# Unit diagonal in A, an inverse without seeds, one square per output, A and M in one operation each

### What is the reference?

```python
xn = layernorm(x)                                   # x: (8, 256, 256)
# s: attention branch, per head, over 256 tokens
q, k, v = silu(conv4(xn @ W_qkv)); q, k = l2norm(q), l2norm(k)
beta = sigmoid(xn @ W_b); decay = exp(-exp(A_log) * softplus(xn @ W_a + dt_bias))
for t: state = state * decay
       delta = (v_t - k_t @ state) * beta;  state += outer(k_t, delta);  o_t = q_t @ state
y = o * silu(xn @ W_z);  y = y * rsqrt(mean(y*y) + 1e-6) * norm_w;  s = y @ W_out
# g: 8 experts, top 2 of softmax(gelu(xn @ rw1) @ rw2)
# term = gelu(xn @ w1[e] + b1[e]) @ w2[e] + b2[e] where chosen, else the bias-only value
out = x + s * silu(g)
```

### What was edited?

A32 now carries -A with an inclusive diagonal; GpSimd sets the diagonal to -1 with a select on A's result (before, it subtracted the diagonal from the decays ahead of A). The residual then needs no product with the identity. The first level of the inverse starts from a tile that already holds the identity, written once, into which a predicated copy puts the sub-diagonal entries, so no seed product precedes it. The squares of y are one activation with a sum on VectorE in place of four with accumulators; two small steps (the floor of the norms, the epsilon) move from VectorE to GpSimd. Signs are turned where -A is used. In the prologue the order of loads on GpSimd's queue changes, the first projections no longer wait for the output weights, and the first x_other is loaded there.

```diff
+def other_rows(sp, A, S, i, NT):
+
+    rows = A["x"].rearrange("(n p) h -> p n h", p=P)[:, NT * (i + 1):NT * (i + 2), :]
+    sp.dma_start(S["xo"][i % PAIR][:], rows).then_inc(S["s_xo"][i % PAIR], 16)
...
             # prologue, SyncE
+            other_rows(sp, A, S, 0, NT)
...
             # prologue, GpSimd
+            g.dma_start(S["eh"][:, 0], A["wexp"][0]).then_inc(S["s_ehd"][0], 16)
+            g.dma_start(S["fh"][:, 1], A["wattn"][1][:, 0:FW]).then_inc(S["s_fhd"][1], 16)
             g.dma_start(S["oh"][:, 0:2], A["wattn"][0:2, :, FW:HW].rearrange("h p w -> p h w")).then_inc(S["s_ohd"], 16)
-            g.dma_start(S["eh"][:, 0], A["wexp"][0]).then_inc(S["s_ehd"][0], 16)
             g.memset(S["accf"][:], 0.0).then_inc(s_cst, 1)
             g.memset(S["acca"][:], 0.0).then_inc(s_cst, 1)
-            g.memset(S["nP"][:].rearrange("p k u t -> p (k u t)").bitcast(F32), 0.0).then_inc(s_cst, 1)
-            g.dma_start(S["fh"][:, 1], A["wattn"][1][:, 0:FW]).then_inc(S["s_fhd"][1], 16)
+            g.memset(S["nP"][:, 1:].rearrange("p k u t -> p (k u t)").bitcast(F32), 0.0).then_inc(s_cst, 1)
             pool.wait_ge(S["s_raw"][0], 16)
             pool.wait_ge(S["s_fhd"][0], 16)
-            pool.wait_ge(S["s_ohd"], 16)
-            for k in range(HPARTS):
+            for k in range(FRONT):
                 low_half(g, S, "head", 0, k).then_inc(S["s_hlo"], 1)
             pool.wait_ge(S["s_raw"][1], 16)
...
             # prologue, VectorE
+            v.tensor_copy(S["nP"][:, 0], ident[:].unsqueeze(1).to_broadcast([P, 4, P]))
...
-            decay(v.tensor_scalar(S["ngin"][:], S["col"][:, :, 0:32], -1.0, None, ALU.mult))
+            decay(v.tensor_scalar(S["nbeta"][:], S["col"][:, :, 32:64], -1.0, None, ALU.mult))
...
             # main phase, SyncE
-                if x.j < NO:
-                    spare(sp, s_oT, x.j, PAIR)
-                    sp.dma_start(xo[x.q][:], A["x"].rearrange("(n p) h -> p n h", p=P)[:, NT * (x.j + 1):NT * (x.j + 2), :]) \
-                        .then_inc(s_xo[x.q], 16)
+                i = x.j + 1
+                if i < NO:
+                    spare(sp, s_oT, i, PAIR)
+                    other_rows(sp, A, S, i, NT)
...
             # main phase, GpSimd
-                    b = S["col"][:].rearrange("p n w -> p (n w)")[:, ch * 64 + 32 + 2 * x.j:ch * 64 + 34 + 2 * x.j]
+                    b = S["nbeta"][:].rearrange("p n w -> p (n w)")[:, ch * 32 + 2 * x.j:ch * 32 + 2 * x.j + 2]
                     ins = g.tensor_tensor(four(Ib)[:, :, ch], ident[:].unsqueeze(1).to_broadcast([P, 2, P]),
                                           b.unsqueeze(2).to_broadcast([P, 2, P]), ALU.mult)
                 ins.then_inc(s_Ib, 1)
 
-            def decays_strict(x):
-
-                ready(pool, s_E1b, x.j)
-                spare(pool, s_A, x.j)
-                g.tensor_tensor(Eb[:], E1b[:], Ib[:], ALU.subtract).then_inc(s_Eb, 1)
+            def unit_diagonal(x):
+
+                ready(pool, s_A, x.j)
+                spare(pool, s_Ah, x.j)
+                g.affine_select(out=A1[:], in_=A32[:], pattern=[[0, 4], [1, P]], compare_op=ALU.not_equal, fill=-1.0, base=0,
+                                channel_multiplier=-1).then_inc(s_A1, 1)
 
             def unit(x):
 
                 ready(pool, s_ssq, x.j)
                 spare(pool, s_qkn, x.j)
-                g.tensor_tensor(rn[:], ssq[:], S["half"][:], ALU.pow).then_inc(s_rn, 1)
+                g.tensor_scalar(sfl[:], ssq[:], 1e-24, None, ALU.max).then_inc(s_sfl, 1)
+                ready(pool, s_sfl, x.j)
+                g.tensor_tensor(rn[:], sfl[:], S["half"][:], ALU.pow).then_inc(s_rn, 1)
...
-                g.tensor_tensor(Al[x.q][:], A32[:], Ah[x.q][:], ALU.subtract).then_inc(s_Al, 1)
+                g.tensor_tensor(Al[x.q][:], A1[:], Ah[x.q][:], ALU.subtract).then_inc(s_Al, 1)
...
+                g.tensor_scalar(yme[:], ysum[:], 1e-6, None, ALU.add).then_inc(s_yme, 1)
+                ready(pool, s_yme, x.j)
...
+            pool.wait_ge(S["s_ohd"], 16)
+            for k in range(FRONT, HPARTS):
+                low_half(g, S, "head", 0, k).then_inc(s_hlo, 1)
...
-                at_lag(2, decays_strict)
+                at_lag(2, unit_diagonal)
...
             # main phase, ScalarE
-                ready(act, s_A, x.j)
+                ready(act, s_A1, x.j)
                 spare(act, s_rs[1], x.j, PAIR)
-                a.copy(Ah[x.q][:], A32[:]).then_inc(s_Ah, 1)
+                a.copy(Ah[x.q][:], A1[:]).then_inc(s_Ah, 1)
...
-                for n in range(4):
-                    ins = a.activation(ysq[:, n, :], y[x.q][:, n // 2, n % 2, :], ACT.Square, accum_out=ysum[:, n:n + 1])
-                ins.then_inc(s_ysq, 1)
+                a.activation(ysq[:], y[x.q][:].rearrange("p c v t -> p (c v) t"), ACT.Square, scale=P ** -0.5).then_inc(s_ysq, 1)
...
             # main phase, VectorE
-                v.tensor_reduce(ssq[:], sq[:], AX_X, ALU.add).then_inc(s_ssum, 1)
-
-            def norms_floor(x):
-
-                ready(dve, s_ssum, x.j)
-                v.tensor_scalar(ssq[:], ssq[:], 1e-24, None, ALU.max).then_inc(s_ssq, 1)
+                v.tensor_reduce(ssq[:], sq[:], AX_X, ALU.add).then_inc(s_ssq, 1)
...
-                ready(dve, s_Eb, x.j)
-                spare(dve, s_Ah, x.j)
-                spare(dve, s_Al, x.j)
+                ready(dve, s_E1b, x.j)
+                spare(dve, s_A1, x.j)
                 if x.j:
                     dve.wait_ge(s_nP[0], (x.j - 1) * NLEV + 1)
                     dve.wait_ge(s_nP[1], (x.j - 1) * NLEV + 1)
-                for w in range(2):
-                    ins = v.tensor_tensor(four(A32)[:, w], sims[:, :, 0, :], four(Eb)[:, w], ALU.mult)
-                ins.then_inc(s_A, 1)
+                both = sims[:, :, 0, :].unsqueeze(1).to_broadcast([P, 2, 2, P])
+                v.tensor_tensor(four(A32), both, four(E1b), ALU.mult).then_inc(s_A, 1)
...
-                    ins = v.tensor_tensor(four(M32[x.q])[:, w], sims[:, :, 1, :], four(E1b)[:, w], ALU.mult)
-                ins.then_inc(s_M, 1)
+                both = sims[:, :, 1, :].unsqueeze(1).to_broadcast([P, 2, 2, P])
+                v.tensor_tensor(four(M32[x.q]), both, four(E1b), ALU.mult).then_inc(s_M, 1)
...
-                v.tensor_tensor(new, src, mk.unsqueeze(1).to_broadcast(wide), ALU.mult).then_inc(s_nP[ch], 1)
+                mk = mk.unsqueeze(1).to_broadcast(wide)
+                if k == 0:
+                    v.copy_predicated(new, mk.bitcast(mybir.dt.uint16), src).then_inc(s_nP[ch], 1)
+                else:
+                    v.tensor_tensor(new, src, mk, ALU.mult).then_inc(s_nP[ch], 1)
...
-                                ALU.subtract).then_inc(s_r[ch], 1)
+                                ALU.add).then_inc(s_r[ch], 1)
...
-            def y_norm(x):
+            def y_sums(x):
 
                 ready(dve, s_ysq, x.j)
-                spare(dve, s_yr, x.j)
-                v.tensor_scalar(yme[:], ysum[:], 1.0 / P, 1e-6, ALU.mult, ALU.add).then_inc(s_yss, 1)
+                spare(dve, s_yme, x.j)
+                v.tensor_reduce(ysum[:], ysq[:], AX_X, ALU.add).then_inc(s_yss, 1)
...
-                    v.tensor_tensor(dst, dst, prod[:], ALU.add).then_inc(s_acc, 1)
+                    v.tensor_tensor(dst, dst, prod[:], ALU.subtract).then_inc(s_acc, 1)
...
-                at_lag(1, norms_floor)
                 at_lag(0, conv, 0, 2)
-                at_lag(4, y_norm)
+                at_lag(4, y_sums)
...
             # main phase, TensorE
-                pe.wait_ge(s_hlo, HPARTS * (x.j + 1))
+                pe.wait_ge(s_hlo, HPARTS * x.j + FRONT)
...
-                    mm(b_X[:, ch].rearrange("p a w t -> p (a w t)"), id16[:, 0:P], id16[:],
-                       start=True, stop=False, skip_group_check=True)
                 for w in range(2):
                     grow = lambda a, lhs, rhs: mm(blocks(b_X[:, ch, a, w, :], k, a), lhs, rhs, start=False, stop=True,
                                                   skip_group_check=True)
                     xt = XX[x.q][:, ch, 1, w, :]
                     if k == 0:
                         new = nP[:, 0, 2 * ch + w, :]
-                        grow(0, new, blocks(id16[:, 0:P], 0, 0))
-                        last = grow(1, id16[:, 0:P], blocks(new, 0, 1))
+                        for a, lhs, rhs in ((0, new, id16[:, 0:P]), (1, id16[:, 0:P], new)):
+                            last = mm(b_X[:, ch, a, w, :], lhs, rhs, start=(w == 0 and a == 0), stop=True, skip_group_check=True)
...
-                    for m, lhs in enumerate((id16[:, 0:P], Ah[x.q][:, unit(ch, w), :], Al[x.q][:, unit(ch, w), :])):
-                        last = mm(b_s[:, w, :], lhs, Dh[ch][:, w, :], start=(m == 0), stop=(m == 2))
+                    for m, lhs in enumerate((Ah[x.q][:, unit(ch, w), :], Al[x.q][:, unit(ch, w), :])):
+                        last = mm(b_s[:, w, :], lhs, Dh[ch][:, w, :], start=(m == 0), stop=(m == 1))
...
```

(31 more changed lines are left out.)

### What does the profiler show before the change?

The page is one execution under the profiler, slowest core; times in us unless marked ns, Lnnn a source line. Parts: engine busy times, 40 slices in busy tenths (PEclk is TensorE's granted clock), DMA queues, the critical chain, the costliest instruction groups (busy, mean ns, idle before and its releaser), DMA issues.

```text
span 441.5 us, 11960 instructions; the slowest of 8 cores (433.9 to 441.5 us)
## 1 busy us (share of the span) xinstructions
PE 376.4 (85%) x4170; PEld 321.3 (73%) x4170; DVE 354.7 (80%) x932; ACT 332.9 (75%) x855; POOL 310.0 (70%) x340
## 2 busy tenths in 40 slices
PE   0133879799899999999999999999998999987774
PEld 0123667678798989888888888888886878875652
DVE  5618488879899999899989898989798989977433
ACT  1426556757989898988898989898986998976441
POOL 5284489664888888797988898889885856334211
PEclk9997798979999999999999999999998999999875
DMA  8939967856639493949295939484947000000000
GB/s 175 232 123 255 214 177 176 202 146 167 158 98 185 140 226 111 184 121 239 81 206 145 213 99 209 130 188 115 209 137 164 9 19 2 2 1 1 2 0 25
DMA packets 16986, 58.36 MB, mean 132 GB/s; under 512 B 1912, under 2 KB 6560, under 8 KB 12832
## 3 DMA queue, kind: packets, MB, share of 16 engines
q1 hardware_dynamic: 10144, 40.82, 31.2%
q0 software_dynamic: 6784, 16.78, 23.8%
HBM read 74.07 MB, written 0.29 MB: 168 GB/s over the span
## 4 chain that ended last, share of the span: by engine, by line
PE 54%; issue 15%; DVE 12%; DMA 4%; ACT 4%; POOL 2%; SPq 0%; ACTq 0%; DVEq 0%; POOLq 0%
PE b_shared L1480 9%; PE b_shared L1518 7%; PE b_shared L1504 6%; PE b_X L1682 4%; DMA x_other<-in_x 4%; PE b_shared L1492 4%; PE b_shared L1770 3%; DVE conv L1071 2%; PE b_shared L1734 2%; PE b_P L1670 2%; DVE neg_P L1150 2%; PE b_shared L1655 2%; PE b_s L1750 2%; PE b_shared L1646 1%; PE b_s L1716 1%
## 5 line engine op out<-in xcount | busy, mean ns | idle before, releaser
L1071 DVE SCALAR_TENSOR_TENSOR conv<-b_shared,conv_w,conv 128x255 f32<-128x255 f32 (+2 forms) x192 | 82.8, 472 | 19.6 <-ACT conv L829 19.2
L67 POOL TENSOR_TENSOR expert_lo<-weights_raw,expert_hi 128x512 f16<-128x512 f32 x64 | 73.8, 1157 | 6.5 <-DMA expert_hi<-in_wexp 6.2
L880 ACT CAST X_XT<-b_X 128x256 f16<-128x256 f32 x160 | 60.2, 384 | 8.3 <-PE b_X L1682 8.1
L67 POOL TENSOR_TENSOR front_w_lo<-weights_raw,front_w_hi 128x512 f16<-128x512 f32 x48 | 58.4, 1235 | 10.1 <-DMA out_w_hi<-in_wattn 9.8
L1150 DVE TENSOR_TENSOR neg_P<-b_P,level_masks 128x128 f16<-128x128 f32 x160 | 45.2, 282 | 15.9 <-PE b_P L1670 15.3
L1670 PE MATMUL b_P<-X_XT,A_hi 128*128 128x64 f16 x384 | 43.8, 196 | 5.0 <-ACT X_XT L880 2.7
L1682 PE MATMUL b_X<-neg_P,X_XT 128*128 128x64 f16 x320 | 39.3, 195 | 2.0 <-DVE neg_P L1150 1.7
L745 POOL TENSOR_TENSOR E_strict_beta<-E_incl_beta,identity_beta 128x512 f32<-128x512 f32 x16 | 20.3, 1269 | 29.1 <-DVE E_incl_beta L1105 29.1
L1682 PE MATMUL b_X<-X_XT,neg_P 128*128 128x64 f16 x320 | 39.0, 194 | 0.0
L1670 PEld LDWEIGHTS b_P<-X_XT,A_hi 128*128 128x128 f16 x384 | 30.2, 102 | 11.3 <-issue 4.3
L1480 PE MATMUL b_shared<-xT_hi,front_w_hi 128*128 128x256 f16 x128 | 26.8, 294 | 11.1 <-PEq L77 7.9
(11 more groups left out here) (281 smaller groups left out, 1410.0 us busy)
## 6 DMA issues: line engine op xcount, KB each, us to landing
weights_raw<-in_wattn SPq DMA_DIRECT2D x16, 1024.0 KB, 7.3
weights_raw<-in_wexp SPq DMA_DIRECT2D x16, 1024.0 KB, 9.6
expert_hi<-in_wexp POOLq DMA_DIRECT2D x16, 512.0 KB, 10.5
front_w_hi<-in_wattn POOLq DMA_DIRECT2D x16, 384.0 KB, 9.9
decay_rows<-decay_scratch SPq DMA_DIRECT2D x16, 256.0 KB, 7.4
out_w_hi<-in_wattn POOLq DMA_DIRECT2D x8, 256.0 KB, 13.4
x_other<-in_x SPq DMA_DIRECT2D x7, 256.0 KB, 12.3
small_inputs<-in_small SPq DMA_DIRECT2D x1, 265.0 KB, 3.1
```

What stands on the lines that cost most here:

```text
L67: return g.tensor_tensor(S[lo][:, slot, here], S["raw"][:, raw % RAWS, cols], S[hi][:, slot, here], ALU.subtract)
L880: a.copy(grown(XX[x.q], ch, k), grown(b_X, ch, k)).then_inc(s_X[ch], 1)
L1071: ins = v.scalar_tensor_tensor(cv[:, m, old:], src, tap_weight(S, x.j, m, tap), cv[:, m, old:], ALU.mult, ALU.add)
```

### How long did it take before?

| | before |
|---|---|
| time, median of 3 | 443.89 us (443.08 to 444.22) |
| profiled execution | 443.65 us, span of its slowest core 441.5 us |
| spans of the 8 cores | 433.9 to 441.5 us |
| mean granted TensorE clock of the cores | 0.950 to 0.966 |
| PE busy | 376.4 us (85%) |
| DVE busy | 354.7 us (80%) |
| ACT busy | 332.9 us (75%) |
| POOL busy | 310.0 us (70%) |
| chain that ended last | PE 54%, issue 15%, DVE 12%, DMA 4%, ACT 4%, POOL 2% |

### What happened to the run time?

The edit cost 1.3% of the run time.

| | before | changed |
|---|---|---|
| time, median of 4 | 443.57 us | 449.4 us (448.58 to 453.42) |
| ratio to before | | 1.0127 (95%: 1.0102 to 1.0151) |
| span of the slowest core in the profile | 441.5 us | 446.5 us |
| mean granted clock of the cores | 0.950 to 0.966 | 0.951 to 0.971 |
| PE / DVE / ACT / POOL busy | 376.4 / 354.7 / 332.9 / 310.0 us | 371.1 / 364.4 / 325.1 / 308.2 us |

The change made the kernel slower by 1.3%. A second timing of the same program gave 449.09 us and 1.0129 (1.0101 to 1.0157). In some executions, here the one of 453.42 us, one die shows a lower granted clock (0.90 to 0.92) and the time is longer; ratios and intervals leave them out.

A forecast was written before the change was run, and what follows sets the result against it. The prediction counted two places, the start and the 16 rounds of 21.4 us: 443.9 - 3 - 3 (start) - 4 (rounds) = 434 us, range 427 to 442; faster by over 0.3% 0.84, within 0.3% 0.06, slower 0.10.

The forecast's parts named there:

- The step that failed: GpSimd's list in a round: moved some 3 us later by waiting for A, mostly absorbed by 2.5 us of waits.
- the start: Kernel's start: GpSimd's 9.81 us wait for output weights and VectorE's 6.30 us for x_other, counted 3 us saved each.
- The strongest way to the other side: Loop A, select, GpSimd to rnorm, VectorE to A: select of 1.8 us makes rounds 22.1, kernel 447 us; slower: 0.10.
- the sum over squares: VectorE, each round: the sum over squares of y was counted as giving back 0.5 us.
- the gain of 0.25 us a round, 4 us in all: The 16 rounds of 21.4 us: less work on TensorE, VectorE and ScalarE shortens each by 0.25 us, 4 us in 16.
- two terms of 3 us: At the start: 3 us from GpSimd not waiting for output weights, 3 us from loading x_other in the prologue.
- TensorE's saving: TensorE, each round: seed and identity products dropped, eight small ones widened; 0.45 us less work, half on the chain.
- VectorE's A and M in one operation each: VectorE, each round: A and M each made in one operation, about 0.15 us less each.
- The predicated copy of the first level: VectorE's first-level mask, 719 ns on average against 282 for neighbours: becomes a predicated copy, which may or may not keep that.
- 1.5 us less a round: ScalarE, each round: counted as having 1.5 us less.

### Why was the prediction wrong?

The forecast was 434 us, faster with a chance of 0.84; the kernel took 449.4 us, slower by 1.3%.

The main cause. GpSimd used to go on with its list as soon as VectorE's scan of the decays was done; in the changed kernel it goes on only when A is made, later in the round. Its whole list moved with that, and the two low halves of weights (1.14 us each) that come before this stage, and that used to begin 1.78 and 1.08 us ahead of the scan in alternate rounds, now begin 0.11 and 0.82 us behind its start. The two engines shut each other out: the 16 scans took 33.9 us instead of 24.4, single ones up to 3.49 us, and every second round, with such a scan, took 23.17 us against 21.58 us with a scan of 1.87 us. That this collision made the kernel slower is shown by a run: with nothing but a wait for the scan added in front of those two halves, all scans took 1.22 us, the rounds of the same stretch 21.4 us, and the kernel fell from 449.4 to 441.7 us (ratio to before 0.9967 against 1.0127).

The step that failed was the one on GpSimd, which moves everything behind its new wait for A some 3 us back: "GpSimd has 2.5 us of waits in a round to absorb that, so mostly it should hold." It took GpSimd's idle time, 1.17 us of it behind the scan, for slack, and counted only GpSimd's own lateness. It asked when each engine's stage would start, and not what would then run beside it. Both engines' rows held the warning: the same scan took 1.21 to 2.10 us in the kernel before, and the first-level mask 719 ns on average but 0.29 and 1.04 us within one round, the long one ending just behind a low half of GpSimd's.

The collision is half of the miss. Without it the kernel still took 441.7 us where 434 was forecast: the rest is the start, counted too high, and the rounds, which did not come below the 21.4 us they had.

What the Trainium skill says, "SBUF — State Buffer", section "Who interferes with whom", is that a VectorE instruction with two SBUF inputs contends with a GpSimd instruction that reads SBUF. The trace agrees, in both directions: the scan took 3.49 us where the halves came at about the same time, and GpSimd's pair of halves stretched from 2.28 to 3.13 us where the scan's record began 0.8 us earlier. The Trainium skill also says there that the shared ports are an exclusive lock and that the order of issue decides who waits. The order of the records does not settle that here: the scan of 3.49 us began 0.11 us before the halves and was still passed over, and in the other round the scan lost time as well (1.87 us against 1.21).

Point by point:

- The strongest way to the other side was named as a loop, from A over the select and GpSimd's list to rnorm, then over VectorE's list to the next A, of 21.5 us, which a slow select would lengthen. The loop is there, the lengthening had another cause. The select took 0.64 us, not 1.2 or 1.8; what grew was the scan inside the loop. With the collision taken out, the parts read 0.83 us from A to the select, 8.4 us to the end of rnorm and 12.1 us to the next A, 21.4 us in all, and VectorE starts its next step 0.04 us after rnorm ends. With the sum over squares then taken off VectorE as well, it stood for rnorm instead and the rounds stayed at 21.4 us. So the gain of 0.25 us a round, 4 us in all, did not come: it needed rounds of 21.15 us, shorter than this loop, and shorter than the 21.5 us that the prediction itself had worked out for it with a select of 1.2 us. That a later GpSimd alone costs nothing is shown for the kernel before: made to wait for A in every round, it took 439.1 us, less than without (0.9905), in a loop 0.9 us shorter on GpSimd's part.
- The start was counted with 6 us, two terms of 3 us that were sized too large, and gave 0.9: in the kernel before, GpSimd stood 9.81 us for the output weights and VectorE 6.30 us for x_other. GpSimd's wait became waits of 3.08 and 6.98 us for other weights, and the first projection moved from 29.60 to 28.67 us. VectorE's wait did vanish, and was spent on the squares (2.17 us), on ScalarE's first tap (1.83 us) and on a normalization that GpSimd's low halves stretched from 0.75 to 2.40 us. Here the new order of loads moved GpSimd's wait to other loads, 10.06 us in all where it had been 9.81.
- TensorE's saving was real, 5.3 us busy, 0.33 us a round where 0.45 was counted. Its larger part was worth nothing here: with the seed products and the multiplication put back the time was 448.1 us, not to be told from the changed kernel. VectorE's share of the chain that ended last had gone from 12% to 32%.
- VectorE's A and M in one operation each were counted with 0.15 us less each; the pair of operations took 0.75 us and the single one takes 0.68, as the records of the two had overlapped. The sum over squares costs 0.68 us and replaces a step of 0.16 us, as forecast; moving it back to ScalarE, in the kernel with the wait for the scan, left the rounds at 21.4 us. That kernel took 438.2 us, but the gain lay behind the rounds.
- The predicated copy of the first level was left open. It takes 865 ns where the multiplication took 719, but the multiplication in the changed kernel takes 856. So the price is not the copy's. That it comes from what GpSimd does beside it is argued, not shown: single copies took 0.30 us and others 1.30.
- ScalarE was counted with 1.5 us less a round. It shed 7.8 us of busy time in all, 0.5 us a round: the four squares and their sums overlapped, 1.28 us together in one round, and the single one takes 0.63 us. It is off what limits the rounds, as they stayed at 21.4 us with the four put back.

### What carries over to other kernels?

A wait can do a second job: it also sets when the rest of its engine's list runs. Before a stage's wait is replaced by a later one, ask what the list will then run beside, above all between GpSimd and VectorE, and if that matters put a wait in by itself, ahead of the work that would collide. Where an operation's duration differs from round to round on the same shapes, as the scan's did here, suspect a neighbour that shuts it out; price it by its shortest case and look up who runs beside it in the long ones. When a stage gets a later wait, work out the loop that this closes and compare it with the round that you hope for. Where an early wait for a load is removed, look which load comes next in the queue before counting the time as won.

### What did the runs show of the hardware that was not expected?

- The scan of 128x512 f32 took 1.21 to 1.22 us alone and up to 3.49 us beside two GpSimd subtractions in a row: it ended 1.1 us behind the second, so it was passed over by both, although its own record starts 0.11 us before the first of them (240.94 against 241.05).
- GpSimd's select on 128x512 f32, one input, took 0.64 us, half of the 1.27 us of its subtraction of two inputs of that size.
- Making an engine wait helped twice: a wait for the scan in the changed kernel (449.4 to 441.7 us), and a wait for A in the kernel before (443.7 to 439.1 us).
